# Transfers of the expert stage sent behind the x of the second tile, and a wait of their own for the expert rows

**Trace summary.** The page is one execution under the profiler, slowest core; times in us unless marked ns, Lnnn a source line. Parts: engine busy times, 40 slices in busy tenths (PEclk is TensorE's granted clock), DMA queues, the critical chain, the costliest instruction groups (busy, mean ns, idle before and its releaser), DMA issues.

```text
span 1671.6 us, 48181 instructions
## 1 busy us (share of the span) xinstructions
PE 1544.4 (92%) x15353; PEld 1471.7 (88%) x15354; DVE 1206.6 (72%) x2636; ACT 985.2 (59%) x1899; POOL 887.9 (53%) x839
## 2 busy tenths in 40 slices
PE   5999999999976899999999999999999999699995
PEld 3999999999855899999999999999999998588994
DVE  5677767767774787777777787878787876379764
ACT  3556656655543666666666666666666565256663
POOL 5455545555544656565555656565656562067433
PEclk9999999999986999999999999999999999799997
DMA  7233133123134424343434343343434340134322
GB/s 270 85 96 97 54 99 99 52 90 102 49 83 76 85 62 85 71 82 74 79 77 77 79 73 83 68 85 65 87 62 94 58 86 9 32 102 125 94 63 63
DMA packets 241784, 136.75 MB, mean 82 GB/s; under 512 B 158143, under 2 KB 230361, under 8 KB 241241
## 3 DMA queue, kind: packets, MB, share of 16 engines
q1 hardware_dynamic: 226409, 123.17, 31.9%
q10 hardware_dynamic: 15344, 13.20, 2.9%
HBM read 107.21 MB, written 29.10 MB: 82 GB/s over the span
## 4 chain that ended last, share of the span: by engine, by line
PE 67%; DVE 11%; issue 9%; SPq 4%; ACT 3%; POOL 3%; DMA 2%; DVEq 1%; ACTq 1%; POOLq 0%
PE ps L360 19%; PE ps L362 16%; PE ps L361 16%; PE ps L776 5%; PE ps L641 5%; DVE ht_h L1627 3%; PE ps L750 3%; PE ps L764 2%; DVE ht_l L1299 1%; ACT ps L1217 1%; DVE hid_l L1299 1%; DMA xin<-x 1%; DVE wc_lo L1299 1%; SPq L391 1%; PE ps L830 1%
## 5 line engine op out<-in xcount | busy, mean ns | idle before, releaser
L1801 POOL TENSOR_TENSOR rstd<-vare,minus_half 128x2 f32<-128x2 f32 x99 | 82.4, 832 | 361.7 <-DVE vare L1405 361.7
L1299 DVE TENSOR_TENSOR hid_l<-hid,hid_h 128x512 fp32r<-128x512 f32 x264 | 193.8, 739 | 86.6 <-ACT hid_h L1146 81.8
L360 PE MATMUL ps<-xh,wc_hi 128*128 128x256 f32 x720 | 207.3, 288 | 11.2 <-DVE xl L1299 9.3
L360 PE MATMUL ps<-wc_hi,hid_h 128*128 128x256 f32 (+1 forms) x680 | 200.7, 295 | 11.2 <-DVE hid_l L1299 11.2
L362 PE MATMUL ps<-xh,wc_lo 128*128 128x256 f32 x720 | 204.2, 284 | 0.0
L361 PE MATMUL ps<-xl,wc_hi 128*128 128x256 f32 x720 | 204.2, 284 | 0.0
L361 PE MATMUL ps<-wc_lo,hid_h 128*128 128x256 f32 (+1 forms) x680 | 193.6, 285 | 0.0
L362 PE MATMUL ps<-wc_hi,hid_l 128*128 128x256 f32 (+1 forms) x680 | 193.3, 284 | 0.0
L1046 ACT ACTIVATE hid<-ps,cols 128x256 f32<-128x256 f32 x272 | 114.2, 471 | 128.2 <-PE ps L362 128.2
L1943 POOL TENSOR_TENSOR stage<-stage,amax 128x1024 f32<-128x1024 f32 x64 | 122.3, 1911 | 108.7 <-DVE amax L1589 108.7
L1921 POOL TENSOR_TENSOR stage<-stage,maskf 128x1024 f32<-128x1024 f32 x64 | 165.1, 2603 | 7.3 <-DMA stage<-fside_Bx16xSxS 7.3
(11 more groups left out here) (288 smaller groups left out, 5063.5 us busy)
## 6 DMA issues: line engine op xcount, KB each, us to landing
stage<-fside_Bx16xSxS SPq DMA_DIRECT2D x124, 256.0 KB, 5.0
ada<-emb_dram SPq DMA_DIRECT2D x124, 128.0 KB, 2.8
xin<-x SPq DMA_DIRECT2D x144, 64.0 KB, 2.1
out<-stage SPq DMA_DIRECT2D x144, 64.0 KB, 2.0
l_out<-yout SPq DMA_DIRECT2D x35, 256.0 KB, 2.2
shared<-l_out ACTq DMA_DIRECT2D x34, 256.0 KB, 2.9
l_out<-yout SPq DMA_DIRECT2D x128, 64.0 KB, 2.0
xin<-l_out SPq DMA_DIRECT2D x126, 64.0 KB, 2.1
```

Source lines behind the costliest of these rows:

```text
L360: pe.matmul(o, lhs[0], rhs[0], start=first, stop=False)
L1299: return dve.tensor_tensor(out_t, whole, high.bitcast(F32), ALU.subtract)
L1801: pool.tensor_tensor(to[:, :], of[:, :], minus_half[:, :], ALU.pow).then_inc(sem_rstd, 1)
```

**Timings so far.**

| what | value |
|---|---|
| median of 3 runs | 1672.66 us (1672.22 to 1674.4) |
| the profiled execution | 1673.43 us, span 1671.6 us |
| TensorE matmul busy | 1544.4 us (92%) |
| VectorE, ScalarE, GpSimd busy | 1206.6, 985.2, 887.9 us |
| 34 to 46 us: TensorE busy, granted clock | 5.61 of 12.00 us, 0.72 |
| 46 to 58 us: TensorE busy, granted clock | 12.00 of 12.00 us, 1.00 |
| TensorE's longest wait for x from 22 to 80 us | 6.4 us |

**Reference program.**

```python
h = gelu(einsum('bsh,bhi->bsi', x, Wi[expert_idx]) + bi[expert_idx])      # 256 -> 1024
o = einsum('bsi,bih->bsh', h, Wo[expert_idx]) + bo[expert_idx]            # 1024 -> 256
r = o + x
y = (r - mean(r)) * rsqrt(var(r) + 1e-12)
return y * gamma[expert_idx] + beta[expert_idx]
```

**Change tried.** SyncE no longer issues the general rows, the embedding weights and the fills right behind the first x and the expert rows. It first waits for and issues the x of the second tile (`a_next(0)`), then the first piece and its masks, and then those transfers, ahead of the loop over the experts. The general rows now count on `small_in`, which eight small transfers had before, and GpSimd waits for the three expert rows alone.

```diff
@@ block.sync @@
             for n in range(len(EROWS)):
                 sp.dma_start(erows[:, n, :, :], inp["erows_packed"][n].partition_broadcast(P)).then_inc(s["rows_in"], 16)
-            sp.dma_start(rows[:, :, :], inp["rows_packed"].partition_broadcast(P)).then_inc(s["rows_in"], 16)
-            sp.dma_start(w_ada[:, :, :], inp["L1_cond_W_ada"].rearrange("(c p) n -> p c n", p=P)).then_inc(s["ada_w_in"], 16)
-            sp.dma_start(b_ada, inp["L1_cond_b_ada"].partition_broadcast(P)).then_inc(s["ada_w_in"], 16)
...
             sp.wait_ge(s["route_ready"], 3)
+            sp.wait_ge(s["wrap_ready"], 1)
+            a_next(0)
+            piece_in(0)
+            sp.dma_start(rows[:, :, :], inp["rows_packed"].partition_broadcast(P)).then_inc(s["small_in"], 16)
+            sp.dma_start(w_ada[:, :, :], inp["L1_cond_W_ada"].rearrange("(c p) n -> p c n", p=P)).then_inc(s["ada_w_in"], 16)
+            sp.dma_start(b_ada, inp["L1_cond_b_ada"].partition_broadcast(P)).then_inc(s["ada_w_in"], 16)
             fill_c()
-            sp.wait_ge(s["wrap_ready"], 1)
-            piece_in(0)
-            a_next(0)
             with sp.Fori(0, E - 1) as e:
@@ block.vector, late_rows @@
-                dve.wait_ge(s["rows_in"], 16 * (1 + len(EROWS)))
+                dve.wait_ge(s["small_in"], 16 * 9)
@@ block.gpsimd @@
             pool.wait_ge(s["route_ready"], 3)
-            pool.wait_ge(s["rows_in"], 16 * (1 + len(EROWS)))
+            pool.wait_ge(s["rows_in"], 16 * len(EROWS))
             with pool.Fori(0, E - 1) as e:
                 a_tiles(e)
```

**Forecast.** The prediction took TensorE to be bounded by the arrival of x where the expert stage's first tile hands over to the second. Third transposes 1.1 us later plus 2.5 us slow clock made 3.6 us slower: 1676.3 us, range 1671 to 1680.5.

**Outcome.** Run time stayed within half a per cent, up by 0.27%.

| | before | after |
|---|---|---|
| median of 10 runs | 1672.44 us (1670.23 to 1674.86) | 1677.43 us (1675.58 to 1678.02) |
| ratio | | 1.0027, 95% interval 1.0018 to 1.0036 |
| profiled execution, span | 1673.43 us, 1671.6 us | 1677.12 us, 1675.3 us |
| TensorE matmul busy | 1544.4 us | 1542.8 us |

What follows compares the result with a forecast made beforehand.

Steps and rivals of the forecast that it cites:

- the first tile's stall: TensorE, first tile of the expert stage: second x lands near 34.2, removing about 6 us idle and 2.5 us slow clock.
- the stall would come back one tile later: Before the third x, TensorE wants it at 46.5 us, idles some 10 us and again comes back at half clock.
- the sign of the sum: Whole kernel: 1.1 + 2.5 = 3.6 us slower; chances slower 0.53, within 0.2% 0.36, faster 0.11.
- the arrival of the third x: Third x issued near 52 us and landing near 56.5; its transposes start at 56.5 instead of 55.38, 1.1 us later.
- the clock's 2.3: Slow clock on TensorE behind the start of the third transposes, claimed to cost 2.5 us.
- the later tiles, bound by TensorE, would keep the shift: Tiles after the third x's arrival: bound by TensorE, they keep the 3.6 us loss.
- the count of issues: SyncE between second and third x: from 32.4 us, 3.7, 1.6, 2.4, 4.2 and 7.7 us of work, ending near 52.
- The rival in which the freed queue brings the third x about 5 us sooner: Third x some 5 us sooner, idle short enough for the clock, 3 us gained: 1669.5 us; faster given 0.11.

**Why the prediction was right, and what it mis-sized.**

The main cause of the 5.0 us: the change moves 2.2 MB of rows and embedding weights and 1.8 MB of fills from a place where SyncE would otherwise stand idle to one between the second x and the third. The third x is then issued at 53.80 us instead of 48.71, TensorE, which wants it at 47.0, idles 10.9 us in one piece (6.4 before, one tile earlier) and comes back at half clock. In the changed kernel the buffer of the third x was free at 41.87 us and SyncE issued the x 11.9 us later; before, it issued it 0.2 us after the buffer came free (48.49). Issuing the fills in the attention stage instead took the whole loss away: 1672.2 us against 1673.1 of the kernel before in that comparison.

- That the first tile's stall would go, some 8.5 us of idle and slow clock, was right. GpSimd's addition of the bias row was released by VectorE and started at 28.68 us instead of 32.69, the second x was issued at 30.20 instead of 36.02, and the first tile ended 8.4 us earlier (37.97 against 46.33).
- That the stall would come back one tile later, and longer, was right: forecast some 10 us, measured 10.9. So was the sign of the sum, at 5.0 us against a forecast of 3.6.
- The term that was mis-sized is the arrival of the third x: forecast 56.5 us, measured 57.87. The forecast added up SyncE's issues from the second x to the third and came to 52; the x was issued at 53.80. Behind the fills, weights, store and masks took SyncE 9.0 us (44.78 to 53.80) and not 7.7: the issue of Wo took 0.91 us instead of 0.41, and the step from there to the store 2.4 instead of 1.7. The register loads took 2.9 instead of 2.4 and the fills 4.6 instead of 4.2, the first piece and masks 3.0 instead of 3.7, and the landing 4.1 instead of 4.5. The sum then is 57.91 - 55.38 = 2.5 us for the arrival, plus 0.67 for the transposes at half clock (1.11 against 0.44) and 1.64 for the products behind them (4.64 against 3.00 us): 4.8 us, of which the clock's 2.3 had been forecast as 2.5.
- That the later tiles, bound by TensorE, would keep the shift was right: it is 4.84 us at the second tile's end, and the first addition of the embedding, at the end of the expert stage, starts 5.02 us later (490.12 against 485.10). The two profiled spans differ by 3.7 us and the medians by 5.0; single runs of one kernel scatter by more than that difference.
- What the forecast had wrong in its reasoning is what fills the time. It counted issues and took the transfers themselves to be free once the queue was not full. With 1.84 MB in a single issue in the place of the fills the kernel took 1676.6 us, a store of 0.4 us stood blocked for 7.66, and the third x was issued 4.3 us later than with nothing in that place; with the fills' register loads and seven issues of 256 bytes each it took 1674.9, and the x came 1.9 us later; with the fills themselves, 5.1 us. SyncE's issue time and the drain of the queue run side by side. With the fills out of the way the count of issues gave 46.3 us for the third x, and it was issued at 48.69. So the count came out close here in part by luck.
- The rival in which the freed queue brings the third x about 5 us sooner, with a gain of 3 us, did not come: the x came 1.4 us later than forecast. Even with the fills issued in the attention stage the queue was not free: the next store took 3.18 us to issue.

Not tried: keeping rows, embedding weights and fills all out of the first 60 us. Nor was any run made with the rows and embedding weights back in their old place and the fills behind the second x, so the share of those 2.2 MB in the delay is not shown. Whether both stalls can be removed at once is open; no variant here that left any of the bulk there gained more than 0.9 us.

**What to carry to other kernels.**

A transfer moved out of the way of one wait lands in the way of the next: write down for the issuing queue what stands ahead of each urgent transfer, in issue time and in bytes, and expect a delay of at least the longer of the two. Bulk belongs where the issuing engine would be idle and no urgent load follows closely, even if it seems to hold up the first one. And where one early stall is worth 8 us, as the first tile's was, ask what the next tile then wants 8 us sooner.

**What the runs showed of the hardware that was not expected.**

- Bulk in a queue shows not only as a late landing but as a long issue, and on an instruction that has nothing to do with it. The store of 256 KB took 0.40 to 0.45 us to issue in five of the kernels, 3.18 and 4.13 us behind 4.3 MB of rows, embedding weights and expert weights (with the fills issued in the attention stage, and in their old place), and 7.66 us with another 1.8 MB in one issue ahead of it.
- An estimate, from the size of what was issued and the GB/s of the stretch up to that moment: at the start of the three blocked stores 3.1, 3.3 and 4.7 MB were still to be moved, and when they passed 1.9, 1.8 and 1.8. Two stores that passed at once had 1.7 MB (the fills' issues without their bytes) and 2.0 MB (the changed kernel) ahead of them. That fits a queue which takes no more above some 2 MB of this traffic; whether bytes or the number of pieces set the limit is not shown.
- Address registers and issues are not small. Four register loads took about 2.9 us (37.23 to 40.14) and seven issues 4.64 us, though seven of 256 bytes each took 2.80. The Trainium skill's page "DMA: Bandwidth & Descriptors", section "Issuing engines are not separate DMA queues", calls the time that a sequencer needs for an issue usually small beside the transfer. Here the fills' 7.5 us of loads and issues stand beside 1.84 MB, which at the 319 GB/s of the stretch from 46 to 58 us is 5.8 us (an estimate), so in this case it is not small.
- Each kernel in which TensorE idled 5.6 to 11 us paid for it again behind the idle stretch: in the kernel before and all seven variants the transposes that followed took 1.1 us in place of 0.44.
